# A cross-attention and expert layer on one core: two query projections as one 2x2 block product of seven products

### What is the reference?

```python
def attn(query, kv):                       # query = layernorm(x), 2048 x 512; kv = ctx, 2048 x 512
    q = (query @ Wq + bq)                  # 512 x 4096: 8 groups of 4 heads of 128
    k_, v_ = split(kv @ Wkv + bkv)         # 512 x 2048: 8 key heads and 8 value heads
    scores = einsum("blkgd,bmkd->bkglm", q, k) * scale
    o = einsum("bkglm,bmkd->blkgd", softmax(scores), v)
    return o @ Wo + bo
x = x + attn(layernorm(x), ctx)
x = x + ffn(layernorm(x))                  # 8 experts of rank 16, the best two of each token
```

### What was edited?

Two units that share a group (1024 tokens) become a "duo". The weights of a group are a 2x2 matrix of blocks of 256 x 256 (rows of Wq by pairs of heads), the normalised x of the two units a 2x2 matrix of blocks of 256 x 512. Seven products of a weight operand and an x operand replace eight block products. The x operands of both duos are made once at the start, split, and kept in memory as 14 blocks of 1 MB; each duo loads its seven blocks into four buffers. The weight operands are made per group (four combinations on VectorE, seven instead of four splits). VectorE puts the products together with 14 sums per duo, ScalarE copies the first product and makes the high part of the sum, GpSimd makes the low part. The output projections of two units follow the products. The orders of the start and of the tail are rewritten, and the ring of PSUM banks in the tail changes.

```diff
+PROD = [(k, r) for k in (1, 6, 2, 7, 4, 5, 3) for r in range(2)]
+OP_OF = {1: 0, 2: 1, 6: 2, 7: 3, 5: 4, 4: 5, 3: 6}
+BUF_OF = {0: 0, 1: 1, 2: 2, 3: 3, 5: 0, 4: 2, 6: 1}
+COMBOS = {2: 2, 4: 1, 3: 3, 6: 4}
...
+        x_dram = nc.dram_tensor("x_dram", (DUOS, OPS, P, 2 * D * 2), F32, kind="Internal").ap()
-        xT_h, xT_l = sb("xT_h", [P, KC, TOK], F32R), sb("xT_l", [P, KC, TOK], F32R)
+        xo = sb("xo", [P, OPS, 2, 2, D], F32R)
...
+            def store_blocks(duo, pairs_done):
+                sp.wait_ge(diff_low, pairs_done)
+                sp.wait_ge(tile_emptied, tile_no["x", DUO_TILES[pairs_done - 1][1]] + 1)
+                for op in range(OPS):
+                    sp.dma_start(x_dram[duo, op], xo[:, op]...).then_inc(blocks_stored, 16)
+            def load_block(p, op, used):
+                sp.wait_ge(prod_filled, used)
+                sp.dma_start(xo[:, BUF_OF[op]]..., x_dram[p, op]).then_inc(block_loaded[BUF_OF[op]], 16)
+            def duo(g, p, first):
+                if first:
+                    sp.wait_ge(blocks_stored, 16 * DUOS * OPS)
+                load_block(p, 5, product(1))
+                if p == 0:
+                    load_wo(wo_v[:, bass.ds(g * G, G), :], QLOWS + OPS * g + OPS)
+                load_block(p, 4, product(6))
+                load_block(p, 6, product(2))
...
+                if not last:
+                    load_block(1 - p, 0, product(4))
+                    load_block(1 - p, 2, product(5))
...
+                    load_block(1 - p, 1, product(3))
+                    load_block(1 - p, 3, product(3))
...
+            def query_low(d, c, r):          # GpSimd
+                pool.wait_ge(q_high, d * 8 + HIGH_AT[c, r])
+                low(q_place(qT_l, c, r), slot_of(c, r)..., q_place(qT_h, c, r)).then_inc(q_low, 1)
...
+            def first_product(d, p, r):      # ScalarE
+                act.copy(slot_of("x", r), ring[:, product_slot(p, 1, r), :]).then_inc(copied, 1)
...
-            def query_low(u, h):             # VectorE
-                nc.vector.scalar_tensor_tensor(out=qT_l[:, :, h, :], in0=ring[:, q_slot(h), :]..., ...)
+            def y_sum(d, p, r):              # VectorE
+                nc.vector.tensor_tensor(slot_of("y", r), product_of(d, p, 6, r), slot_of("x", r), ALU.add).then_inc(summed, 1)
+            def query_sum(d, p, c, r):
+                nc.vector.scalar_tensor_tensor(out=slot_of(c, r), in0=product_of(d, p, k, r), scalar=q_bias(c, r),
+                                               in1=slot_of(what, r), op0=ALU.add, op1=ALU.add).then_inc(summed, 1)
...
-            def queries(g, T, u, h):         # TensorE
-                for c in range(KC):
-                    last = passes(ring[:, q_slot(h), :], (w_h[:, c, cols], w_l[:, c, cols]),
-                                  (xT_h[:, c, tok], xT_l[:, c, tok]), c == 0, c == KC - 1)
+            def product(g, p, k, r):
+                before = {6: None, 1: None, 2: "x", 7: "y", 4: "c11", 5: "z", 3: "c21"}[k]
+                if before == "x":
+                    pe.wait_ge(copied, d * 2 + r + 1)
+                elif before is not None:
+                    pe.wait_ge(summed, d * len(SUMS) + SUM_AT[before, r])
...
+                for c in range(2):
+                    last = passes(ring[:, slot, :], (w_h[:, op, c, rows], w_l[:, op, c, rows]),
+                                  (xo[:, buf, 0, c, :], xo[:, buf, 1, c, :]), c == 0, c == 1)
+            def scores(d, k, c):
+                pe.wait_ge(q_low, d * 8 + max(LOW_AT[name, 1] for name in (("c12", "c22") if k else ("c11", "c21"))))
...
+            def duo(g, p, first):            # TensorE; "outputs" only if not first
+                product(g, p, 1, 0), product(g, p, 1, 1), product(g, p, 6, 0), product(g, p, 6, 1)
+                outputs(2 * d - 2, 0)
+                product(g, p, 2, 0), product(g, p, 2, 1), product(g, p, 7, 0), product(g, p, 7, 1), product(g, p, 4, 0)
+                outputs(2 * d - 2, 1)
+                product(g, p, 4, 1), product(g, p, 5, 0), product(g, p, 5, 1), product(g, p, 3, 0)
+                out(0), scores(d, 0, 0), product(g, p, 3, 1), out(1), scores(d, 0, 1)
+                outputs(2 * d - 1, 0), out(2), out(3), outputs(2 * d - 1, 1), out(4), out(5)
+                scores(d, 1, 0), out(6), out(7), scores(d, 1, 1)
```

More of the change, by code:

```diff
@@ L80, in start_order @@
                 order.append(("c", part * PTILES + 4 + t))
-            if t >= 4:
-                order.append(("x", 4 * j + t - 4))
+            if j == 1 and t >= 4:
+                order.append(("x", late[t]))
+            if j == STEPS - 1:
+                order.append(("x", early[t]))
         for b in range(PTILES // 4):
@@ L85, in start_order @@
                 order.append(("K", j, b, k))
+                if j == 0 and b == 1:
+                    order.append(("x", late[k]))
                 if b == 1 and chunk == CHUNKS - 1 and part + 1 < PARTS:
@@ L91, in start_vector_order @@
 def start_vector_order(order):
[L93 to L99, removed]
+    after = {("V", 0, 1): [("S", 8)], ("V", 0, 5): [("S", 12)], ("V", 0, 6): [("n", 8), ("n", 12)],
+             ("V", 1, 3): [("n", 10), ("n", 14)],
+             ("V", 2, 5): [("S", 0)], ("K", 2, 0, 0): [("S", 4)], ("K", 2, 1, 3): [("n", 0), ("n", 4)]}
+    runs = ([8, 12, 9, 13], [10, 14, 11, 15], [0, 4, 1, 5, 2, 6, 3, 7])
+    for run in runs:
+        for a, b in zip(run, run[2:]):
+            after["x", a] = [("n", b)]
     steps = []
@@ L236, in q_slot @@
[L236 to L244, removed]
+        tail_slot = {name: n % 2 for n, name in enumerate(ring_tail)}
+        ring_counted = [name for name in ring_tail if name[0] != "O"]
+        pos.update({name: FIRST_UNIT + n for n, name in enumerate(ring_counted)})
@@ L248, in build @@
+        DUO_TILES = [(8 + i, 12 + i) for i in range(4)] + [(i, 4 + i) for i in range(4)]
         kv_order = [name for name in START if name[0] in "KV"]
@@ new lines, in w_combos, with w_source @@
+        def w_combos(first):
+            memory = (low_or_x[:, 0:D], low_or_x[:, D:2 * D], sT[:, 0:D], sT[:, D:2 * D]) if first else (
+                parts[:, 3, :], parts[:, 6, :], parts[:, 4, :], parts[:, 5, :])
+            return [m.rearrange("p (k n) -> p k n", k=2) for m in memory]
+        def w_source(op, first):
+            s2, s1, s3, s4 = w_combos(first)
+            return (w_block(0, 0), w_block(0, 1), s2, s3, s1, w_block(1, 1), s4)[op]
+        EXPERT_BANKS = ((2, 3, 6), (7, 4, 2))
@@ L330, in _ @@
                 load_c(t)
-            for t in range(4):
+            for t in range(9, 12):
                 load_x(t)
@@ L356, in _, with keys_at @@
                     sp.wait_ge(tile_filled, tile_no["c", last] + 1)
-                    for t in range(last - 3, last + 1):
+                    for t in range(last - 11, last - 7):
                         load_x(t)
+            def keys_at(g, T):
+                return keys_dram[bass.ds(g * HD, HD), T * UTOK:(T + 1) * UTOK]
             def values_at(g, T, i):
@@ L363, in values_at, with load_keys, load_values @@
                 return rows.rearrange("k (n i d) -> k i n d", i=2, d=HD)[:, i]
-            def unit(g, T, first):
-                step, u = STEPS + g, g * UNITS + T
+            def load_keys(g, T, u):
+                if not isinstance(u, int) or u > 0:
+                    sp.wait_ge(k_low, u)
+                sp.dma_start(k_raw.rearrange("p b l -> p (b l)"), keys_at(g, T)).then_inc(k_loaded, 16)
+            def load_values(g, T, u):
+                if not isinstance(u, int) or u > 0:
+                    sp.wait_ge(v_low, u)
+                for i in range(2):
+                    sp.dma_start(v_raw[i * L:(i + 1) * L], values_at(g, T, i)).then_inc(v_loaded, 16)
@@ new lines, in load_block, with product @@
+            def load_block(p, op, used):
+                sp.wait_ge(prod_filled, used)
+                sp.dma_start(xo[:, BUF_OF[op]].rearrange("p s k n -> p (s k n)").bitcast(F32), x_dram[p, op]
+                             ).then_inc(block_loaded[BUF_OF[op]], 16)
+            def duo(g, p, first):
+                d = g * DUOS + p
+                last_group = isinstance(g, int) and g == NKV - 1
+                last = last_group and p == DUOS - 1
+                def product(k):
+                    return d * len(PROD) + PROD_AT[k, 1] + 1
@@ new lines, in duo @@
+                load_block(p, 5, product(1))
[3 more added lines that the diff above has]
+                if first:
+                    for m in range(len(kv_order) - SLOTS, len(kv_order)):
+                        sp.wait_ge(kv_stored[m % SLOTS], kv_value[m])
+                load_block(p, 6, product(2))
+                load_keys(g, 2 * p + 1, 2 * d + 1)
+                if p == 1 and last_group:
+                    sp.wait_ge(wo_low, (STEPS + g) * KC + KC)
@@ L511, in _ @@
-            for T in range(1, UNITS):
-                unit(0, T, False)
+                    normalise(2 * d - 1, 0)
```

(247 more changed lines are left out.)

864 lines of the change are left out of this document (485 added, 379 removed), and 4 rows, old and new, of the table VECTOR_TAIL.

### What does the profiler show before the change?

One profiled execution on the slowest core, in us unless ns is written; L12 is line 12 of the kernel. 1 busy time (PEld: TensorE's weight loads), 2 busy tenths in 40 slices (PEclk: granted clock), 3 DMA queues, 4 the chain that ended last, 5 costly groups with the idle time before them and its releaser, 6 DMA issues.

```text
span 1124.1 us, 16312 instructions
## 1 busy us (share of the span) xinstructions
PE 1089.7 (97%) x5581; PEld 900.5 (80%) x5581; DVE 732.4 (65%) x1276; ACT 526.8 (47%) x1242; POOL 443.3 (39%) x387
## 2 busy tenths in 40 slices
PE   7999999889999999999999999999999999998887
PEld 5888888668888888888888888888888888876785
DVE  4453644367666777667667766766766667677756
ACT  3111211275555655665556556556555565544220
POOL 1341424154535443553445353435533554533000
PEclk9999999989999999999999999999999999999988
DMA  8644654302101010110011011101010110110004
GB/s 300 187 126 139 185 165 135 94 19 66 61 24 57 20 56 19 56 56 19 19 56 61 23 56 28 56 19 56 21 54 19 56 56 22 30 35 1 1 1 150
DMA packets 68470, 73.17 MB, mean 65 GB/s; under 512 B 8608, under 2 KB 41416, under 8 KB 68432
## 3 DMA queue, kind: packets, MB, share of 16 engines
q1 hardware_dynamic: 68432, 72.67, 21.2%
HBM read 51.68 MB, written 20.97 MB: 65 GB/s over the span
## 4 chain that ended last, share of the span: by engine, by line
PE 93%; DVE 4%; ACT 1%; DMA 1%; POOL 0%; issue 0%; SPq 0%; DVEq 0%
PE banks L1022 28%; PE banks L1023 27%; PE banks L1024 26%; PE turn L1124 5%; PE banks L1111 3%; PE banks L1112 3%; PE turn L1035 2%; DVE y L820 1%; DMA raw<-in_L_xattn_Wkv_dram 1%; DVE stats L746 0%; DVE xT_l L706 0%; DVE s_mem L934 0%; DVE qT_l L824 0%; ACT qT_h L534 0%; DVE oT_l L706 0%
## 5 line engine op out<-in xcount | busy, mean ns | idle before, releaser
L1022 PE MATMUL banks<-wo_h,oT_h 128*128 128x512 f32 x512 | 205.2, 401 | 0.2 <-DVE qT_l L706 0.2
L1022 PE MATMUL banks<-xT_h,w_h 128*128 128x512 f32 x512 | 204.1, 399 | 0.0
L1023 PE MATMUL banks<-wo_l,oT_h 128*128 128x512 f32 x512 | 200.9, 392 | 0.0
L1023 PE MATMUL banks<-xT_l,w_h 128*128 128x512 f32 x512 | 200.9, 392 | 0.0
L1024 PE MATMUL banks<-wo_h,oT_l 128*128 128x512 f32 x512 | 200.4, 391 | 0.0
L1024 PE MATMUL banks<-xT_h,w_l 128*128 128x512 f32 x512 | 199.9, 391 | 0.0
L534 ACT ACTIVATE qT_h<-banks,g_bias 128x512 fp32r<-128x512 f32 x128 | 88.0, 688 | 118.7 <-PE banks L1024 118.6
L820 DVE TENSOR_TENSOR y<-banks,y 128x512 f32<-128x512 f32 x144 | 97.9, 682 | 49.6 <-PE banks L1024 48.6
L450 POOL TENSOR_TENSOR low_or_x<-low_or_x,row_inv 128x512 f32<-128x512 f32 x64 | 67.4, 1053 | 152.6 <-DVE row_inv L811 152.6
L533 ACT ACTIVATE oT_h<-turn 128x512 fp32r<-128x512 f32 x136 | 74.4, 596 | 110.1 <-PE banks L1024 59.2
L429 POOL TENSOR_TENSOR pT_l<-s_mem,pT_h 128x512 fp32r<-128x512 f32 x64 | 82.8, 1293 | 102.7 <-ACT pT_h L533 102.7
(11 more groups left out here) (140 smaller groups left out, 2077.6 us busy)
## 6 DMA issues: line engine op xcount, KB each, us to landing
raw<-in_L_xattn_Wkv_dram SPq DMA_DIRECT2D x8, 1024.0 KB, 5.8
values_dram<-s_mem SPq DMA_DIRECT2D x64, 128.0 KB, 2.5
keys_dram<-s_mem SPq DMA_DIRECT2D x32, 256.0 KB, 2.5
raw<-in_L_xattn_Wq_dram SPq DMA_DIRECT2D x8, 1024.0 KB, 5.5
k_raw<-keys_dram SPq DMA_DIRECT2D x32, 256.0 KB, 3.2
raw<-in_L_xattn_Wo_dram SPq DMA_DIRECT2D x8, 1024.0 KB, 5.3
v_raw<-values_dram SPq DMA_DIRECT2D x64, 128.0 KB, 2.8
y<-in_ctx_dram SPq DMA_DIRECT2D x16, 256.0 KB, 4.1
```

The costliest lines, as they stand in the source:

```text
L1022: mm(dst, stat[0], mov[0], start=start, stop=False)
L1023: mm(dst, stat[0], mov[1], start=False, stop=False)
```

### How long did it take before?

| what | before |
|---|---|
| time, median of 3 | 1126.84 us (1126.31 to 1127.21) |
| profiled execution | 1126.03 us, span 1124.1 us |
| TensorE busy | 1089.7 us, 97% of the span |
| VectorE busy | 732.4 us, 65% |
| ScalarE busy | 526.8 us, 47% |
| GpSimd busy | 443.3 us, 39% |
| moved by DMA | 73.17 MB, mean 65 GB/s |
| mean granted TensorE clock | 0.982 |

### What did the forecast say?

TensorE was taken to bound the kernel where the change acts: 1127 less 44 for fewer matmuls, plus 6 for duo waits, plus 6 at the start, less 3 in the tail gave 1092 us, range 1076 to 1118 us.

### What happened to the run time?

New time over old: 0.9886, so faster.

The changed kernel takes 1111.99 us (median of four executions, 1111.40 to 1113.71) against 1126.57 us before (also four). The ratio is 0.9886, with a 95% interval of 0.9856 to 0.9916: about 1.1% faster, not the 3.1% that was forecast. The profiled execution took 1111.75 us, with a span of 1109.5 us and a mean granted clock of 0.974.

The account below looks back on a forecast made before the run.

Parts of the forecast that it names:

- 44 us of fewer matmuls: In the duos: twelve matmuls fewer at 0.23 us, 2.8 us per duo, 16 times over, 44 us saved, all on the path.
- 6 us of waits in the duos: In the duos: new TensorE waits, each product waiting on a sum in a ring of four banks, 6 us more in all.
- 6 us at the start: At the start: seven 1 MB block stores must land before the first block load, 6 us more.
- 3 us back from the tail: In the tail: 13.6 us of idle TensorE in the last 84 us; the new order may return 3 us.
- TensorE bounds the duos, and 12 matmuls fewer save 2.8 us each: In the duos: TensorE busy throughout, so 84 query matmuls instead of 96 save 2.8 us per duo.
- 0.4 us of new waits per duo: In each duo: 0.4 us of waits allowed, with VectorE about 84% and GpSimd about 73% busy, below TensorE.
- mostly hidden: In the duos: seven block loads of 5.5 us each, under 39 us of 49, should cost TensorE little.
- The way to a slower kernel, over 2.8 us of waits in each duo: In the duos: longer product chain with late block loads; at 4 us each, about 1153 us; chance of slower 0.12.

### Why was the prediction wrong?

The forecast was 1092 us, from 44 us of fewer matmuls, less 6 us of waits in the duos and 6 us at the start, and 3 us back from the tail. The kernel took 1112.0 us against 1126.6. The main cause is the start: the second duo begins 27.3 us later than the third unit did before, because the block stores (1 MB each, 14 in all) held up TensorE in two waits of 10.2 and 11.0 us, and because GpSimd's work, ahead of the load of the first keys, held up the first duo behind them. With the block stores cut to an eighth the second duo still began 13.8 us late; with GpSimd's last bias sums shortened as well it began 25.2 us earlier than in the changed kernel. That 1112 lies inside the stated range of 1076 to 1118 us does not bear the sum out: the range has no term of this size at the start.

- **TensorE bounds the duos, and 12 matmuls fewer save 2.8 us each: right.** With the last product of each duo done twice the kernel took 1157.1 us, 45.1 us more, 0.235 us for each of 192 matmuls. Between the second and the last duo a duo takes 2.30 us less than two units did.
- **0.4 us of new waits per duo: about right.** 2.8 less 2.30 leaves 0.5. VectorE at 82% and GpSimd at 72% busy stayed under TensorE's 99.6%, and the block loads of 6.9 us are mostly hidden: between 280 and 960 us TensorE waited 2.7 us for them in all. What makes up the rest of the 0.5 is not shown.
- **6 us at the start: this step failed.** It counted only that seven stores must land before the first block load (the kernel waits for all 14), and priced neither what the stores do to other transfers nor the new order of the start. Up to the second duo TensorE waited 0.5 us for a block load. Yet the second duo starts 27.3 us later than the third unit did, where the forecast's terms make it about 4 us later (6 less one duo's 2.4). The runs give it two parts:
  1. The block stores, 7 MB at a time, were put ahead of key stores in one queue. A key store then took 19.45 and 15.08 us instead of a median of 2.7, three staging slots were not enough, and TensorE stopped for 10.2 and 11.0 us. The kernel before with such stores alone was 29 us slower. The changed kernel with the stores cut to an eighth took 1097.8 us, 14.2 us less.
  2. Under the second of these waits lay GpSimd's chain: seven weight splits (10.2 us) and eight bias sums (9.9 us), behind which SyncE loads the first keys and blocks. The kernel before made these sums ahead of its four weight splits and had ended them by 178 us, 25 us before it loaded the first keys. With the sums shortened as well the kernel took 1087.3 us, 10.4 us less again.
- Both parts together are 24.7 us; the split between them holds for this order of taking them away, since the sums were not shortened with full stores. The 1087 us, 5 us under the forecast, is the time of a kernel that leaves out work, and shows only where the loss lies. Even there the second duo starts 2.1 us later than the third unit did, though 12 matmuls are gone: the first duo waits 13.9 us for keys and scores where the first two units waited 7.5. No run isolated this.
- **3 us back from the tail: too small, and not by its mechanism.** The last duo and the tail took 9.7 us less, of which 2.3 are a duo's own gain. The forecast was of TensorE's idle time in the last 84 us. That fell from 13.6 to 10.7 us, but a new wait of 7.0 us stands just ahead of it: from the start of the last duo to the end the idle time is 18.5 us before and 17.7 after. In the same stretch TensorE's busy time fell from 134.3 to 125.5 us, at a mean granted clock of 0.91 before and 0.94 after. What raised the clock was not isolated, so this gain was luck in part.
- **The way to a slower kernel, over 2.8 us of waits in each duo, did not come.** The loss was paid once, at the start.

Spreading the block stores one by one behind other stores gave 1103.8 us, and a queue of their own 1109.9 us. So the loss is not just the order in one queue. On their own queue the stores made a 1 MB weight load late instead, which ScalarE used at 108.8 us and not at 99.0, and in both runs new waits for the copy of the first product, 7.7 and 5.8 us, came as the wait before that product shrank to 1.2 and 3.0 us. How much of the 14 us is order and how much bytes is not settled, since each of these runs moved other waits too.

### What carries over to other kernels?

A saving that is repeated in a saturated loop can be read from matmul spacing, and the gain per duo came within 0.1 us of the forecast here (2.30 against 2.4); the price of preparing it once has to be read as carefully, transfer by transfer. When a batch of large stores joins a queue, ask which small transfers behind it give buffers back, and how many buffers there are. When a wait is removed and only half of the time returns, follow the chain of waits again: a second chain that ended at nearly the same time may lie under the first. When a change rewrites the order of a start, look also at old work that now stands on the way to the first step of the loop, as the bias sums did here.

### What did the hardware show besides?

After the wait of 10.2 us TensorE's matmuls of 512 columns came every 0.43 us, not every 0.23, for some 3 us: the lower of the clock's two levels, 1.2 GHz against 2.4. From 118 to 124 us the mean granted clock was 0.62. Eight such matmuls cost 1.6 us more than at the full clock, so this wait cost more than its length. After the wait of 11.0 us the stretch from 226 to 240 us has a granted clock of 0.79; its 48 matmuls would take 11 us at 0.23:

```profile
118.00:124.00 6.00, 5.42 (x19) 4.52 (x20) 3.08 (x6) 0.60 (x1) 0.00 (x0) 0.62 0.61 182
...
200.00:226.00 26.00, 15.82 (x70) 12.76 (x68) 8.69 (x11) 4.47 (x8) 20.84 (x15) 0.85 0.92 368
226.00:240.00 14.00, 13.15 (x48) 10.69 (x49) 5.09 (x8) 2.96 (x5) 4.86 (x5) 0.79 0.77 246
```

The seven stores of the second batch, from the first issue at 202.87 us to the landing of the key store behind them at 224.61, moved, with that key store, 7.6 MB in 21.7 us, 350 GB/s. All transfers together moved 368 GB/s from 200 to 226 us, with the DMA engines busy for 0.92 of that time, so these stores were nearly all that moved.
